# Attention beside a routed expert layer: unread full-array products in 78 steps, and PSUM dealt out anew

**Profiler page.** One profiled execution on the slowest core, in us unless ns is written; L12 is line 12 of the kernel. 1 busy time (PEld: TensorE's weight loads), 2 busy tenths in 40 slices (PEclk: granted clock), 3 DMA queues, 4 the chain that ended last, 5 costly groups with the idle time before them and its releaser, 6 DMA issues.

```text
span 898.1 us, 14343 instructions
## 1 busy us (share of the span) xinstructions
PE 745.8 (83%) x4679; PEld 390.0 (43%) x4679; DVE 564.1 (63%) x2160; ACT 444.5 (49%) x709; POOL 265.6 (30%) x424
## 2 busy tenths in 40 slices
PE   3672868878979999888999999889999999697775
PEld 2551323323354545545565555545555553232222
DVE  5659656536656667557665666667576667464753
ACT  2213133433546665557465665657475755343553
POOL 6106825725021212102111111101011114557482
PEclk9655555555588979699896989999797988555757
DMA  5964102102192524417052432516070402111031
GB/s 148 246 198 196 51 18 71 51 19 72 34 317 74 162 75 124 123 36 208 17 163 74 124 123 84 165 39 209 12 204 21 118 15 66 36 27 50 21 95 57
DMA packets 97682, 88.55 MB, mean 99 GB/s; under 512 B 8224, under 2 KB 85320, under 8 KB 97608
## 3 DMA queue, kind: packets, MB, share of 16 engines
q1 hardware_dynamic: 93304, 78.89, 29.8%
q0 software_dynamic: 4096, 8.40, 3.0%
q10 hardware_dynamic: 208, 0.35, 0.2%
HBM read 50.10 MB, written 21.25 MB: 79 GB/s over the span
## 4 chain that ended last, share of the span: by engine, by line
PE 65%; DVE 14%; ACT 6%; issue 6%; another core or an unknown queue 3%; POOL 3%; SPq 1%; DMA 1%; ACTq 0%; DVEq 0%
PE ov L716 20%; PE aux L684 17%; PE aux L765 10%; PE aux L724 3%; PE sc L638 3%; DVE maxes L897 2%; DVE maxes L893 2%; PE sc L640 2%; PE sc L639 2%; ACT probs L591 2%; PE sc L702 2%; DVE junk L898 1%; ACT hid L602 1%; PE aux L747 1%
## 5 line engine op out<-in xcount | busy, mean ns | idle before, releaser
L591 ACT ACTIVATE probs<-sc 128x1024 f32<-128x1024 f32 (+3 forms) x384 | 296.8, 810 | 291.7 <-PE sc L702 248.8
L684 PE MATMUL aux<-kT,qT 32*128 32x512 f32 (+3 forms) x768 | 276.1, 533 | 94.5 <-DVE maxes L893 29.1
L509 POOL TENSOR_SCALAR_AFFINE_SELECT probs<-probs 128x256 f32<-128x256 f32 x256 | 103.4, 410 | 530.5 <-ACT probs L591 526.6
L684 PEld LDWEIGHTS aux<-kT,qT 32*128 32x128 f32 x768 | 123.4, 224 | 255.0 <-DVE maxes L893 56.7
L716 PE MATMUL ov<-probs,v 128*32 128x512 f32 (+3 forms) x1536 | 215.0, 640 | 6.6 <-POOL probs L509 6.5
L897 DVE TENSOR_REDUCE maxes<-aux 128x1 f32<-128x128 f32 (+2 forms) x384 | 161.2, 420 | 60.3 <-PE aux L684 51.5
L702 PE MATMUL sc<-qT,kT 32*128 32x512 f32 (+3 forms) x768 | 189.7, 523 | 7.7 <-DMA qT<-mT 3.7
L893 DVE TENSOR_REDUCE maxes<-aux 128x1 f32<-128x512 f32 x256 | 163.5, 684 | 43.5 <-PE aux L684 28.4
L898 DVE CUSTOM_DVE_ANT_0 junk<-aux,cst 128x128 f32<-128x128 f32 x512 | 140.7, 282 | 37.4 <-PE aux L684 30.2
L765 PEld LDWEIGHTS aux<-w2b,hid 128*128 128x128 f32 x624 | 82.6, 206 | 48.8 <-DVE maxes L898 30.8
L765 PE MATMUL aux<-w2b,hid 128*128 128x128 f32 x624 | 96.5, 302 | 0.0
(11 more groups left out here) (111 smaller groups left out, 637.6 us busy)
## 6 DMA issues: line engine op xcount, KB each, us to landing
w1b<-w_scr SPq DMA_DIRECT2D x39, 512.0 KB, 4.7
w2b<-in_L_ffn_W SPq DMA_DIRECT2D x39, 256.0 KB, 3.2
xs<-zero SPq DMA_DIRECT2D x1, 4992.0 KB, 20.2
ys<-ysb SPq DMA_DIRECT2D x19, 256.0 KB, 2.4
xsin<-xs SPq DMA_DIRECT2D x9, 512.0 KB, 4.2
xn<-in_L_attn_x SPq DMA_DIRECT2D x8, 512.0 KB, 5.9
kT<-kqh SPq DMA_DIRECT2D x32, 128.0 KB, 3.1
qT<-kqh SPq DMA_DIRECT2D x32, 128.0 KB, 3.1
```

What stands on the lines that cost most here:

```text
L509: nc.gpsimd.affine_select(out=block_, in_=block_, compare_op=ALU.is_ge, fill=0.0, base=0, pattern=[[0, 2], [1, P]], channel_multiplier=-1) ...
L591: nc.scalar.activation(probs[:, s % 2, 2 * half:2 * half + 2, 0:cols], pair(part)[:, :, 0:cols], ACT.Exp).then_inc(sc_done, 1)
L684: nc.tensor.matmul(bank(part)[:, 0:cols], qT[n % 3][rows, P * i:P * i + P], kT[n % 3][rows, k0:k0 + cols], start=True, stop=True).then_inc ...
```

**Timings so far.**

| | before |
| --- | --- |
| median of 3 runs (lowest to highest) | 888.58 us (887.27 to 912.08) |
| the profiled execution: its time, its span | 899.8 us, 898.1 us |
| mean granted TensorE clock in it | 0.761 of full speed |
| TensorE busy | 745.8 us (83%) |
| VectorE busy | 564.1 us (63%) |
| ScalarE busy | 444.5 us (49%) |
| GpSimd busy | 265.6 us (30%) |

**Task.**

```python
xn = _layernorm(x)
# attention
q, k, v = split(xn @ w_qkv); wei = (q @ k.T) * 8**-0.5
out = softmax(where(causal, wei, -inf)) @ v
attn = out @ w_proj + b_proj
# experts: two of eight for each token
logits = xn @ Wg.T; topk_logits, topk_idx = top_k(logits, 2); w = softmax(topk_logits)
o_e = gelu(xn @ W1[e] + b1[e]) @ W2[e] + b2[e]
x = x + attn + sum_over_chosen(w_e * o_e)
```

**Change tried.**

- In each of 78 steps of the attention units, namely where no part of the kinds rows_in, turn, columns, project, qk or down was listed since the step before, a part "warm" is put ahead of the step. TensorE then waits for the auxiliary bank of the next auxiliary part and issues three 128 x 128 float32 products of two constant tiles into it. Nothing reads them; the next part writes over them.
- The pairs of score banks become three single banks. Scores are one part for each head, with one exponential for each; a hidden block becomes two parts of two chunks. A score or hidden part waits for the exponential (or Gelu) of the part three before it.
- The auxiliary banks become four, and an auxiliary part waits for the part four before it.

```diff
@@ row_phase
-        parts += beside[:1] + [("scores", n, s, half)] + beside[1:]
+        parts += beside[:1] + [("scores", n, s, 2 * half), ("scores", n, s, 2 * half + 1)] + beside[1:]
@@ unit_parts
-            parts.append(("hidden", f, b))
+            parts.extend([("hidden", f, b, 0), ("hidden", f, b, 1)])
...
+    full_array = ("rows_in", "turn", "columns", "project", "qk", "down")
+    here = 0
     for s in range(NS):
...
+        if not any(x[0] in full_array for x in parts[here:]):
+            parts.append(("warm", n, s))
+        here = len(parts)
         parts.extend(row_phase(n, s, group[:4]))
...
+NEXT_AUX = {x: next((y for y in SCHED[i:] if y[0] in FREES), None) for i, x in enumerate(SCHED) if x[0] == "warm"}
+WARM = 3
...
-        sc = [ctx.enter_context(nc.psum_tensor(f"sc{i}", [P, 2, W], F32)) for i in range(2)]
-        aux = [ctx.enter_context(nc.psum_tensor(f"aux{i}", [P, W], F32)) for i in range(3)]
+        sc = [ctx.enter_context(nc.psum_tensor(f"sc{i}", [P, W], F32)) for i in range(3)]
+        aux = [ctx.enter_context(nc.psum_tensor(f"aux{i}", [P, W], F32)) for i in range(4)]
...
@@ ScalarE
-                    nc.scalar.activation(probs[:, s % 2, 2 * half:2 * half + 2, 0:cols], pair(part)[:, :, 0:cols],
+                    nc.scalar.activation(probs[:, s % 2, h, 0:cols], sbank(part)[:, 0:cols],
                                          ACT.Exp).then_inc(sc_done, 1)
@@ TensorE
-                i = AUXI[part] - 3
+                i = AUXI[part] - 4
...
-                    wait(pe, sc_done, PAIRI[part] - 1)
+                    wait(pe, sc_done, SCI[part] - 2)
...
+                elif what == "warm":
+
+                    unit = NEXT_AUX[part]
+                    if unit:
+                        aux_free(unit)
+                        for _ in range(WARM):
+                            nc.tensor.matmul(bank(unit)[:, 0:P], ident, upper, start=True, stop=True)
```

More of the change, by code:

```diff
@@ L211 @@
 AUXI = {x: i for i, x in enumerate(AUX)}
+NEXT_AUX = {x: next((y for y in SCHED[i:] if y[0] in FREES), None) for i, x in enumerate(SCHED) if x[0] == "warm"}
+WARM = 3
 D_AFTER = {x: sum(FREES[y[0]] == "D" for y in AUX[:i + 1]) for i, x in enumerate(AUX)}
 A_AFTER = {x: sum(FREES[y[0]] == "A" for y in AUX[:i + 1]) for i, x in enumerate(AUX)}
-PAIRS = [x for x in SCHED if x[0] in ("scores", "hidden")]
-PAIRI = {x: i for i, x in enumerate(PAIRS)}
+SCU = [x for x in SCHED if x[0] in ("scores", "hidden")]
+SCI = {x: i for i, x in enumerate(SCU)}
 HIGH = {x: i for i, x in enumerate(x for x in SCHED if x[0] in ("xt", "qk", "rows_in"))}
@@ L221 @@
 EVAC = {x: i for i, x in enumerate(x for x in SCHED if x[0] == "evacuate")}
-SELS = {x: i for i, x in enumerate(x for x in SCHED if x[0] == "scores" and x[2] in DIAG)}
+SELS = {x: i for i, x in enumerate(x for x in SCHED if x[0] == "scores" and x[2] in DIAG and x[3] % 2)}
 TURNS = {x: i for i, x in enumerate(x for x in SCHED if x[0] == "turn")}
@@ L231, in both @@
 def both(table, n, s):
-    return max(table["scores", n, s, half] for half in range(2)) + 1
+    return max(table["scores", n, s, h] for h in (1, 3)) + 1
 def wait(eng, sem, value):
@@ L288, in layer_kernel @@
         mneg, mT = sb("mneg", [P, HG, D, 4]), sb("mT", [P, P])
-        junk = sb("junk", [P, 3, P])
+        junk = sb("junk", [P, 4, P])
         ot, rden = sb("ot", [P, 2, W]), sb("rden", [P, 4, HG])
@@ L355, in bank, with sbank @@
         def bank(part):
-            return aux[AUXI[part] % 3]
-        def pair(part):
-            return sc[PAIRI[part] % 2]
+            return aux[AUXI[part] % 4]
+        def sbank(part):
+            return sc[SCI[part] % 3]
         @block.sync
@@ L386, in _ @@
                     else:
-                        sp.wait_ge(sc_ready, both(PAIRI, n - 3, NS - 1))
+                        sp.wait_ge(sc_ready, both(SCI, n - 3, NS - 1))
                     if n % G4 == 0:
@@ L431, in _ @@
                         if b >= GB:
-                            sp.wait_ge(sc_ready, PAIRI["hidden", f - 1, b - GB] + 1)
+                            sp.wait_ge(sc_ready, SCI["hidden", f - 1, b - GB, 1] + 1)
                         experts[b] = sp.value_load(eb[0:1, b:b + 1], min_val=0, max_val=E - 1)
@@ L504, in _ @@
                         in_=xn[:, t, :], in_offset=None).then_inc(scattered, 16)
[L505 to L508, removed]
+                elif what == "scores" and part in SELS:
+                    s, h = part[2:]
+                    pool.wait_ge(sc_done, SCI[part] + 1)
+                    block_ = probs[:, s % 2, h - 1:h + 1, 0:P]
                     nc.gpsimd.affine_select(out=block_, in_=block_, compare_op=ALU.is_ge, fill=0.0, base=0,
@@ L581, in _ @@
                 elif what == "scores":
-                    n, s, half = part[1:]
+                    n, s, h = part[1:]
                     cols = SUB[s][3]
@@ L585, in _ @@
                         act.wait_ge(slots_ready, 1)
-                    act.wait_ge(sc_ready, PAIRI[part] + 1)
+                    act.wait_ge(sc_ready, SCI[part] + 1)
                     if s >= 2:
@@ L590, in _ @@
                         act.wait_ge(pv_done, VALS["values", n - 1, NS - 2 + s] + 1)
-                    nc.scalar.activation(probs[:, s % 2, 2 * half:2 * half + 2, 0:cols], pair(part)[:, :, 0:cols],
+                    nc.scalar.activation(probs[:, s % 2, h, 0:cols], sbank(part)[:, 0:cols],
                                          ACT.Exp).then_inc(sc_done, 1)
                 elif what == "hidden":
-                    f, b = part[1:]
-                    act.wait_ge(sc_ready, PAIRI[part] + 1)
+                    f, b, u = part[1:]
+                    act.wait_ge(sc_ready, SCI[part] + 1)
                     act.wait_ge(down_loaded[b % GB], 32 * (f + 1))
@@ L600, in _ @@
                         act.wait_ge(aux_ready, AUXI["down", f - 1, b - GB, 1] + 1)
-                    for ch in range(CH):
+                    for ch in (2 * u, 2 * u + 1):
                         last_ = nc.scalar.activation(hid[:, b % GB, ch, :],
-                                                     pair(part)[:, ch // 2, BK * (ch % 2):BK * (ch % 2) + BK],
+                                                     sbank(part)[:, BK * (ch % 2):BK * (ch % 2) + BK],
                                                      ACT.Gelu, bias=bias[b % GB][:, ch:ch + 1])
@@ L617, in _ @@
                         last = max(b for b in blocks_of(f - 1) if b % GB // 2 == i)
-                        act.wait_ge(sc_ready, PAIRI["hidden", f - 1, last] + 1)
+                        act.wait_ge(sc_ready, SCI["hidden", f - 1, last, 1] + 1)
                     nc.scalar.copy(xsh[:, W * i:W * i + cols], bank(part)[:, 0:cols]).then_inc(high_done, 1)
@@ L694, in _ @@
                 elif what == "scores":
-                    n, s, half = part[1:]
+                    n, s, h = part[1:]
                     _, j, q, cols = SUB[s]
-                    wait(pe, sc_done, PAIRI[part] - 1)
+                    wait(pe, sc_done, SCI[part] - 2)
                     if s in (0, 4):
                         pe.wait_ge(rows_set[s // 4], 16 * (n + 1))
[L700 to L704, removed]
+                    rows = slice(32 * h, 32 * h + 32)
+                    nc.tensor.matmul(sbank(part)[:, 0:cols], kT[n % 3][rows, P * j:P * j + P],
+                                     qT[n % 3][rows, q:q + cols], start=True, stop=True).then_inc(sc_ready, 1)
                 elif what == "values":
@@ L712, in _ @@
                     else:
-                        pe.wait_ge(sc_done, both(PAIRI, n, s))
+                        pe.wait_ge(sc_done, both(SCI, n, s))
                     for h in range(HG):
@@ L754, in _ @@
                     cols = slice(BK * (b % GB), BK * (b % GB) + BK)
-                    for ch in range(CH):
-                        last_ = split_product(pair(part)[:, ch // 2, BK * (ch % 2):BK * (ch % 2) + BK],
+                    for ch in (2 * u, 2 * u + 1):
+                        last_ = split_product(sbank(part)[:, BK * (ch % 2):BK * (ch % 2) + BK],
                                               w1b[b % GB][:, 0, P * ch:P * ch + P], w1b[b % GB][:, 1, P * ch:P * ch + P],
@@ L761, in _ @@
                     f, b, u = part[1:]
-                    pe.wait_ge(sc_done, PAIRI["hidden", f, b] + 1)
+                    pe.wait_ge(sc_done, SCI["hidden", f, b, 1] + 1)
                     pe.wait_ge(down_loaded[b % GB], 32 * (f + 1))
@@ L897, in _ @@
                             nc.vector.reduce_max(maxes[:, i, other, h:h + 1], bank(part)[:, 0:cols - P], axis=AX.X)
-                        nc.vector.tensor_tensor_reduce(out=junk[:, AUXI[part] % 3, :], in0=bank(part)[:, cols - P:cols],
+                        nc.vector.tensor_tensor_reduce(out=junk[:, AUXI[part] % 4, :], in0=bank(part)[:, cols - P:cols],
                                                        in1=cmask, scale=1.0, scalar=LOW, op0=ALU.add, op1=ALU.max,
```

**Effect.** New time over old: 1.0282, so slower.

The changed kernel takes 920.93 us in the median of 10 runs, against 896.35 us for the kernel before in 10 runs beside it: 1.0282 times as long, 95% interval 1.0224 to 1.0340. It is slower by 2.8%, about 25 us. The profiled execution took 926.19 us, 0.6% over that median, with a span of 924.5 us.

The account below looks back on a forecast made before the run. TensorE was taken to bound the row steps. From 888.6 us, 25 us gained by the unread products and 5 us lost on the banks, with the expert units about even, gave about 869 us, range 835 to 905.

Parts of the forecast that it names:

- Some 25 us gained: Units 0 to 2 and 13 to 15: higher clock returns about 53 us, less unread products' partly hidden 47 us; net 25 us.
- their 47 us: Cost of unread products in about 55 steps of units 0 to 2 and 13 to 15, at 0.86 us a step.
- The premise that TensorE is near 90% busy there: Units 0 to 2 and 13 to 15: TensorE works at half clock and is still near 90% busy.
- The price of a group of three, 0.86 us: Each step given unread products: three products, each at the 285 ns of a down product, cost 0.86 us.
- A fourth auxiliary bank further: I count 5 us lost: Three single score banks let TensorE run less far ahead, a fourth auxiliary bank further; 5 us lost.
- The strongest way to the other side: Expert units: 0.4 us exponential wait in 120 steps, unread products costing the clock's return; about 930 us; slower by over 2%, 0.25.
- The clock rises: Units 0 to 2 and 13 to 15: unread products hold up TensorE's clock, as down products do at 0.93 in expert units.
- The 384 more exponentials are mostly hidden: ScalarE: splitting exponentials adds about 0.2 us each, 384 times; mostly hidden, as ScalarE is 61% busy in the expert units.

**Why the prediction was wrong.**

The prediction was 869 us, a gain of 2.2%; measured is a loss of 2.8%. As shares of the time before, the two lie 0.050 apart. Some 0.034 of that is the 25 us gain forecast for the unread products, which alone measured a small loss; 0.013 is the 5 us counted for the bank deal; 0.004 is the exponentials, counted as nothing.

- **The main cause of the loss.** It comes from three score banks with the fourth score of a step ahead of the values products in TensorE's list. TensorE takes its products in order; the fourth score needs a bank that the exponential of the step's own first score frees, and all that stands behind it waits too (in one step values products that were ready at 536.92 us began at 539.83 us, behind the fourth score at 539.40 us). The changed kernel's trace has 111.4 us of such waits against 1.7 us before. Putting the fourth score behind the values products, with every bank, exponential and unread product kept, brings the ratio to the kernel before from 1.0282 to 0.994. Giving the scores a fourth bank, taken from the auxiliary ones, brings it to 1.0095 and the waits to 3.8 us.
- **"Some 25 us gained" by the unread products, with perhaps half of their 47 us in the first and last units hidden behind the maxima: the step that failed most.** Alone on the kernel before they made it 900.72 us, ratio 1.0055 with an interval of 1.0009 to 1.0102, a small loss. In units 13 to 15 the other products took 29.5 us less of TensorE's time at the higher clock and the unread ones took 27.1 us; the stretch was 132.3 us long before and 132.7 us with them. Had half of the 27.1 us been hidden, it would have come out some 13 us shorter than it did. The premise that TensorE is near 90% busy there was read from two windows; over the whole of units 13 to 15 it is 78% (103.64 of 132.60 us). In the early units it was worse: ScalarE's copy at the middle of unit 3 came at 296.45 us, against 284.31 us before. That loss is there at the copy that ends unit 0 already, 172.19 against 157.42 us, since the clock in it was mostly still low (0.50 and 0.54 in its two halves) and each of its 11 groups of three took 1.49 to 1.65 us. The expert units gave it back: from the copy in unit 3 to the end of unit 12 took 458.9 us, against 471.2 us.
- **The price of a group of three, 0.86 us: too low.** It was three times the 285 ns of a row that has two records for each product. In the changed kernel the 234 unread products hold TensorE for 82.4 us, 1.06 us for three, and in units 13 to 15 of the run with them alone 0.97 us.
- **"A fourth auxiliary bank further: I count 5 us lost": the second step that failed.** The deal of three score and four auxiliary banks, against four and three, costs about 17 us (1.0282 - 1.0095 with unread products, 1.0232 - 1.0039 without). I set a score bank lost against an auxiliary bank gained as if they were depths of one queue. The second does help: taking the fourth auxiliary bank away from the changed kernel made it 983.53 us, ratio 1.1028. But four scores for each step and three banks put one wait into nearly every step.
- **The strongest way to the other side, "slower by over 2%" having had 0.25: right in kind, and partly lucky in number.** It was a wait of 0.4 us in each of the 120 steps of the expert units, with unread products that cost what the clock returns, and it gave about 930 us (888.6 us and 48 us make 936.6; the rest is not explained there). The trace shows 121 such waits between the ends of units 2 and 12, 54.1 us in all, 0.45 us each. But the waits for auxiliary banks that went with the change were 35.8 us there, so that these units grew by only 13.9 us, and 13.2 us more came from units 13 to 15, which it had left out.
- **The clock rises: right.** Its mean went from 0.761 to 0.868, in the expert units to about 1.00, the upper of its two levels of 1.2 and 2.4 GHz.
- **The 384 more exponentials are mostly hidden: right.** With four single banks and no unread products the split alone measured 1.0039, with 1 inside the interval. The price of one, about 0.2 us, is right for its duration and not for what it adds. In the changed kernel's trace an exponential of 128, 256, 384 and 512 columns takes 280, 384, 497 and 603 ns, that is (603 - 280) / 384 = 0.84 ns a column and some 172 ns beside. The Trainium skill gives 186 ns and 0.833 ns a column in "ScalarE: Activation LUTs", section "What ACT_TABLE_LOAD costs", for an activation with immediate scale and bias; the trace agrees within 14 ns. Exponentials in a row overlap, though: four of 512 columns in a row took 2.07 us at 538.75 us. ScalarE's busy time with all of them rose by 24.4 us, which is 0.064 us for each of the 384:

```profile
L591 ACT ACTIVATE probs<-sc 128x1024 f32<-128x1024 f32 (+3 forms) x384 | 296.8, 810 | 291.7 <-PE sc L702 248.8
```

```profile
L598 ACT ACTIVATE probs<-sc 128x512 f32<-128x512 f32 (+3 forms) x768 | 321.2, 495 | 291.1 <-PE sc L708 244.2
```

Taken together, from the kernel before on: split parts 0.0039, unread products with them 0.0056 (1.0095 - 1.0039), the bank deal 0.0187, in all 0.0282. The first two are within their uncertainty, though the unread products alone, at 1.0055, are just outside theirs; the third, 0.019 plus or minus 0.007, is clear.

**What to carry to other kernels.**

Before a pool of buffers is cut, count what one step of the in-order engine puts into it: if the step needs one more buffer than there are, it can wait for its own first consumer, in every step, and everything behind waits with it; moving that last piece behind work that is ready can be worth more than the buffer. Work added to the bottleneck engine to lift its clock has to be paid from what the clock returns, on the same engine: here, in units 13 to 15, 27.1 us were paid for 29.5 us. A wait that vanishes from the profile (here that of the maxima, 45.5 us) is no gain until one has seen what the engine waits for instead.

**What the runs showed of the hardware that was not expected.**

- An unread product is dearer just when it is needed. In the changed kernel's timeline a group of three takes 0.94 us at 782.12 us, where the granted clock is 1.00 (782.1 to 783.1 us), and 1.65 us at 787.08 us, where it has fallen to 0.50 (787.0 to 788.8 us). So the first ones, before the clock has risen, cost nearly twice as much.
- In units 13 and 14 there is a pause in which ScalarE and VectorE start nothing and TensorE's next product waits for them. ScalarE is idle for 6.12 us before 780.58 us in the kernel before and for 7.95 us before 795.26 us in the changed one, both put down to another core or an unknown queue. It is in both kernels, and its cause was not tried.
- A bank more or less can weigh very unevenly: one auxiliary bank was worth 7.5% beside three score banks, while four score banks and three auxiliary ones came within 1% of the kernel before. What of the 7.5% each wait accounts for stays open.
